# Split and reordered first transfers, more warm matmuls and new instruction orders in an adaLN transformer block

### Which function is being tuned?

```python
mod = (_silu(L0_c) @ L0_wmod).reshape(L0_c.shape[0], 6, 1, -1)
sa, ca, ga, sb, cb, gb = (mod[:, 0], mod[:, 1], mod[:, 2], mod[:, 3], mod[:, 4], mod[:, 5])
...
h = _layernorm(x, axis=-1) * (1 + ca) + sa
x = x + ga * _L0_attn_ref(h, L0_attn_Wq, L0_attn_Wk, L0_attn_Wv, L0_attn_Wo)
h = _layernorm(x, axis=-1) * (1 + cb) + sb
x = x + gb * _L0_ffn_ref(h, ...)
```

### Which lines change?

The load of `wmod` is cut in two, its first 256 columns and the rest, and each part has its own semaphore; TensorE waits for the rest only before the modulation's second part. The load of `xT` is cut in two by batch element; element 1's half moves behind `tables`, and `w_v` moves ahead of `tables`. The warm matmuls go from 14, 2 and 6 to 16, 4 and 14 at their three places. The orders of all four engines are new; each has as many letters as before.

```diff
--- before.py
+++ after.py
@@ -47,7 +47,7 @@
 UW = INNER
 ROWS = QG * DK
 
-WARM = [14, 2, 6]
+WARM = [16, 4, 14]
 
 NSB = 2
 QUAD = 4
@@ -83,18 +83,18 @@
 
 ORDER = {
     "pe": (
-        "aaaaasaasaatstbtbttvtstbbttvstbbtbtbtvtstaaataaatvstaatatatvtsatatatvtbbatabtbatvtabtbatsvabbabsbttb"
-        "bvbbtaabbtbbvsbbaasatatvtabtbavabbaaabbaaabbaabbabbaabbsbbaabbsbbttsvtbbtsvtaaatavtabbtavaabbabaabab"
-        "bbbbb"),
+        "aaaasaaasaatstbtbttvbtbstbtbtvtstbtbtstvtaaataatvtstaaatatvtstattvtatatabtbaatvatbatbavsbbbbababtsbb"
+        "btbvtbbatbabvsbbaasatatvtabtabvabbaaabbaaabababbbbaabbabsbabbabstbtsbbvtsattvtaaatvatabvbabbabbaaabb"
+        "bbabb"),
     "act": (
-        "aaaaaaeaeeeaekeebebeekeceebbbbekeceebeebkeceeeekceeaeakeceaaekeeacaaaakcaaacaeabebebbebbbbbbbbbbeeae"
-        "aeaabbaaaababaaaaabbbbababbeeebbbeebbeeeaaaabbbb"),
+        "aaaaaaeeeaeeekabebeekecbbbbeeekebeeecebkeeeeckceeeakeeceaeekeeaaakacaacaaaaceababebbebbebbbbbbbbeeae"
+        "aeaabbaaaaabbaaaabbabbbbeaabbebebebbeeeeaaabbbab"),
     "dve": (
-        "aaaammmmarmmmrmamrkmkmrkbmrkmkrmbkmmrmkmrbkmrkmbrkmkmmkmrrmkmakmrkmarkmmkmakamarkrkaakxxxxakakakxxxx"
-        "mmbrmrkbrkmbbcbrkbbbyybyybkyyyycmmarmrmkrkarckkcaaababaaaaabxxbbaxxabaxbbxxxbmbbmyyyybrmbrmkrbkmyyky"
-        "yrrmckmrckmrkarckkaacbaaaabbbbbb"),
+        "aaammmmarammmmrrakkmkbmmrmkbrmkmkmrmbkrmkmmkmbrmrkmkmkrmrkmkrakmmmrkmkrmkmmakrrkakaaaakaxxxakxakxxxm"
+        "xbrmbmmrbbkbrkbcbrkbyybyybkyyyycmmarmrkmrkarckkcaaababaaaaaxbbbxabaxxabbbxxxbbmxyybyrbmybmrmkyyyykrm"
+        "mrckrmkrmkrckrakckacbaaabbabbbab"),
     "pool": (
-        "lllnlnnnnnnnnnnnnnnnaaaannnnbbbbnnnnaaaabbnnnbbnnnnn"),
+        "nnnlnnnnlnnnlnnlnnnnaaaannnbbnbbnnnnaaaabbnbbnnnnnnn"),
 }
 
 
@@ -228,9 +228,11 @@
         mod_first, mod_rest = ps_t, ps_v
         QB, VB = [0, 1, 0, 0], [1, 1]
 
-        on_act = [("lnmats", lnmats[:], lnmats_in), ("wmod", wmod[:], wmod_in)]
-        on_sync = [("xT", xT[:], xT_in), ("w_qk", w_qk[:], qk_in), ("masks", masks[:], masks_in),
-                   ("tables", tables[:], tables_in), ("w_v", w_v[:], wv_in), ("qks", qks[:], qks_in)]
+        on_act = [("lnmats", lnmats[:], lnmats_in), ("wmod_first", wmod[:, 0:2 * D], wmod_in[:, 0:2 * D]),
+                  ("wmod_rest", wmod[:, 2 * D:], wmod_in[:, 2 * D:])]
+        on_sync = [("xT0", xT[:, 0, :], xT_in[:, 0, :]), ("w_qk", w_qk[:], qk_in), ("masks", masks[:], masks_in),
+                   ("w_v", w_v[:], wv_in), ("tables", tables[:], tables_in), ("xT1", xT[:, 1, :], xT_in[:, 1, :]),
+                   ("qks", qks[:], qks_in)]
         later = [("w_oa", w_oa[:], wo_a_in), ("w_qkv", w_qkv[:], wqkv_in),
                  ("w_ol", w_ol[:], wo_l_in), ("cols", cols[:], cols_in), ("w_1", w_1[:], w1_in), ("w_2", w_2[:], w2_in)]
         L = {n: sem(f"loaded_{n}") for n, _, _ in on_act + on_sync + later}
@@ -486,7 +488,7 @@
                 need("ln_sq", s, n + 1)
                 mm(var[:, 0:T], mean, sq[s][:], start=True, stop=True).then_inc(S["ln_var"][s], 1)
                 if (s, n) == (0, 0):
-                    pe.wait_ge(L["wmod"], 16)
+                    pe.wait_ge(L["wmod_first"], 16)
                     pe.wait_ge(setup, 5)
                     modulation(mod_first, (0, 1))
                     warm(WARM[2])
@@ -496,7 +498,7 @@
                 if s:
                     need("v_sb", 0, 2 * NT)
                 pe.wait_ge(L["lnmats"], 16)
-                pe.wait_ge(L["xT"], 16)
+                pe.wait_ge(L[f"xT{s}"], 16)
                 yield from ln(s, 0, xT[:, s, :])
                 need("ln_h", s, 1)
                 pe.wait_ge(L["w_qk"], 16)
@@ -505,6 +507,7 @@
                        ).then_inc(S["qk_ps"][s], 1)
                     yield
                 if s == 0:
+                    pe.wait_ge(L["wmod_rest"], 16)
                     modulation(mod_rest, range(2, 6))
                     yield
```

### What does the profiler show before the change?

One profiled execution on the slowest core, in us unless ns is written; L12 is line 12 of the kernel. 1 busy time (PEld: TensorE's weight loads), 2 busy tenths in 40 slices (PEclk: granted clock), 3 DMA queues, 4 the chain that ended last, 5 costly groups with the idle time before them and its releaser, 6 DMA issues.

```text
span 185.8 us, 3816 instructions; the slowest of 8 cores (181.4 to 185.8 us)
## 1 busy us (share of the span) xinstructions
PE 159.8 (86%) x1266; PEld 108.8 (59%) x1266; DVE 130.9 (70%) x494; ACT 125.8 (68%) x402; POOL 56.0 (30%) x82
## 2 busy tenths in 40 slices
PE   6699969899999999987969769989998677988863
PEld 4474545547755658764548457645646566876641
DVE  0127897686489677969799962754989988886462
ACT  2334999976797974397853963479779874743763
POOL 0060775463633350224321350002022442440000
PEclk9855999999999999999999987999999978999999
DMA  6998600000000002000020000000200200000000
GB/s 135 270 318 310 229 4 0 0 0 4 0 5 0 0 2 60 2 0 5 0 56 4 0 0 0 4 0 2 56 2 0 60 0 0 4 0 4 2 28 28
DMA packets 2963, 7.39 MB, mean 40 GB/s; under 512 B 512, under 2 KB 1280, under 8 KB 2816
## 3 DMA queue, kind: packets, MB, share of 16 engines
q1 hardware_dynamic: 2656, 6.63, 11.8%
q10 hardware_dynamic: 288, 0.53, 1.2%
HBM read 5.84 MB, written 0.26 MB: 33 GB/s over the span
## 4 chain that ended last, share of the span: by engine, by line
PE 52%; DVE 27%; ACT 9%; issue 4%; DMA 4%; POOL 2%; ACTq 0%; DVEq 0%; POOLq 0%
PE ps_t L433 9%; PE ps_v L453 6%; PE ps_d L553 6%; DVE prob_local L803 5%; PE ps_d L536 5%; DVE rot L924 4%; PE ps_d L597 4%; PE ps_s L402 4%; PE ps_d L519 4%; DMA wmod<-in_wmod 4%; PE ps_v L473 3%; PE ps_s L418 3%; DVE probT L823 3%; DVE rot L270 3%; DVE prob_causal L788 2%
## 5 line engine op out<-in xcount | busy, mean ns | idle before, releaser
L630 ACT ACTIVATE prob_causal<-prob_causal,nmx_causal 128x128 f32<-128x128 f32 x64 | 28.3, 448 | 8.1 <-DVE nmx_causal L788 8.0
L345 POOL TENSOR_TENSOR prob_causal<-prob_causal,inv_causal 128x256 f32<-128x256 f32 (+1 forms) x32 | 25.7, 826 | 25.8 <-DVE inv_causal L830 25.8
L823 DVE COPY probT<-ps_t 128x384 f32<-128x384 f32 (+1 forms) x40 | 24.2, 605 | 12.1 <-PE ps_t L433 11.9
L638 ACT ACTIVATE prob_local<-prob_local,nmx_local 128x128 f32<-128x128 f32 x64 | 24.8, 393 | 3.7 <-DVE nmx_local L803 3.6
L351 POOL TENSOR_TENSOR prob_local<-prob_local,inv_local 128x512 f32<-128x512 f32 x16 | 16.6, 1039 | 34.3 <-DVE inv_local L834 34.3
L553 PE MATMUL ps_d<-w_qkv,hs 128*128 128x512 f32 x48 | 23.9, 608 | 0.4 <-ACT raw L695 0.3
L361 POOL TENSOR_TENSOR raw<-raw,rn 128x256 f32<-128x256 f32 x16 | 9.5, 612 | 39.5 <-DVE rn L911 39.5
L803 DVE CUSTOM_DVE_ANT_0 prob_local<-ps_s,masks,rn 128x128 f32<-128x128 f32 x64 | 18.3, 343 | 2.5 <-PE ps_s L418 2.4
L433 PE MATMUL ps_t<-tables,prob_causal 128*128 128x128 f32 x96 | 16.6, 282 | 2.4 <-DVE probT L823 2.4
L433 PEld LDWEIGHTS ps_t<-tables,prob_causal 128*128 128x128 f32 x96 | 10.7, 140 | 13.3 <-issue 11.2
L578 PE MATMUL ps_d<-tables,rot 128*128 128x128 f32 x64 | 15.1, 277 | 3.4 <-DVE rot L270 3.2
(11 more groups left out here) (110 smaller groups left out, 344.4 us busy)
## 6 DMA issues: line engine op xcount, KB each, us to landing
w_qkv<-in_wqkv SPq DMA_DIRECT2D x1, 1536.0 KB, 13.8
vl<-vl SPq DMA_DIRECT2D x8, 128.0 KB, 2.3
w<-in_w SPq DMA_DIRECT2D x1, 768.0 KB, 15.8
w_v<-in_wv SPq DMA_DIRECT2D x1, 512.0 KB, 7.8
w_oa<-in_wo_a SPq DMA_DIRECT2D x1, 512.0 KB, 9.6
w_ol<-in_wo_l SPq DMA_DIRECT2D x1, 512.0 KB, 14.8
wmod<-in_wmod ACTq DMA_DIRECT2D x1, 384.0 KB, 6.6
w<-in_w SPq DMA_DIRECT2D x1, 384.0 KB, 16.0
```

What stands on the lines that cost most here:

```text
L345: last = nc.gpsimd.tensor_tensor(p, p, inv[0][:, two, t:t + 1].broadcast_to(p.shape), ALU.mult)
L630: A(p[:, cols], p[:, cols], ACT.Exp, scale=-1.0, bias=nmx[0][:, slot, t:t + 1], accum_out=sums[0][:, slot, t:t + 1]).then_inc(exped, 1)
L638: A(p[:, cols], p[:, cols], ACT.Exp, scale=-1.0, bias=nmx[1][:, slot, b:b + 1], accum_out=sums[1][:, slot, b:b + 1]).then_inc(exped, 1)
L823: V_.tensor_copy(probT[m][:, i % NPT[m], :], ps_t[:, 0:n]).then_inc(kept, 1)
```

### How long did it take before?

| What | us |
|---|---|
| Median of 3 runs | 186.87 (186.70 to 187.47) |
| The profiled execution's own time | 187.58 |
| Its span on the slowest core, core 1 | 185.8 |
| Its spans on cores 0 to 7 | 184.3, 185.8, 184.3, 183.6, 181.9, 181.4, 184.6, 185.0 |
| Mean granted clock of TensorE on cores 0 to 7, share of full speed | 0.963, 0.953, 0.960, 0.963, 0.978, 0.991, 0.963, 0.979 |
| Busy on core 1: TensorE, VectorE, ScalarE, GpSimd | 159.8, 130.9, 125.8, 56.0 |
| First scores matmul starts on core 1 | 13.81 |

### Faster or slower?

The edit saved 3.7% of the run time.

The changed kernel took 180.08 us (median of 4 runs, 180.04 to 180.14), the kernel before 187.09 us beside it. The ratio is 0.9626, with a 95% interval of 0.9603 to 0.9649: 7 us or 3.7% faster. The profiled execution took 180.14 us; its cores had spans of 178.2, 178.3, 176.9, 176.2, 176.3, 176.3, 178.3 and 175.9 us, at mean granted clocks of 0.990 to 1.000.

What follows compares the result with a forecast made beforehand. It took the slowest core, up to first scores, as held by one transfer, then half-clock TensorE. Gains of 1.7 and 3 us, less a third of the first and 0.5, made about 4: 182.7 us, between 179.8 and 186.2.

Steps and rivals of the forecast that it cites:

- The modulation no longer holds the layer norm: At the start, a smaller first wmod load has the modulation done by 7.4 us, leaving only rstd: 1.5 to 2 us.
- The clock is worth 3 us at the end: From about 8 to 17 us TensorE on most cores runs at 0.50; keeping full clock saves about 3 us at the end.
- the first term: Shorter wait for wmod before the layer norm's product, put at 1.7 us, about a third of it not passed on.
- Warm matmuls fit into idle time: Ahead of the products, fourteen warm matmuls run where TensorE idles, about 1.7 us at full clock, ending near layer norm readiness.
- One core of eight may still fall: Anywhere in the span, one core may still lose its clock, late or early, and the slowest counts: some 0.5 us off.
- The new orders follow an earlier start; I give them no gain: The four engines' new orders of work only adapt to the earlier start: zero gain counted.
- The terms of the sum: Start gains of 1.7 and 3 us, less about a third of the first and some 0.5 us: about 4 us.

### Why was the prediction right in direction and short in size?

The forecast was 182.7 us, 4.2 us less than before; the changed kernel took 180.08 us, 7 us less. Two causes of about the same size bring this, and the forecast had only the first.

Half of the gain is the start. On the slowest core wmod landed at 7.82 us and TensorE then ran at 0.50 of its clock up to about 18 us. In the changed kernel the layer norm's product starts at 8.02 us instead of 9.38, the clock stays at 1.00, and the first contexts come at 23.5 us instead of 27.4. With the old orders put back into the changed kernel it took 183.82 us against 187.17 before, a ratio of 0.9799, so that the start brings 3.4 us by the medians and 3.8 by the ratio.

The other half is the new orders. Putting the old ones back cost 3.7 us (180.08 to 183.82; 3.2 by the ratios to the kernel before), with transfers and warm matmuls as changed. On two cores that held the full clock for the whole span, one with the old orders and one with the new, the last local scores start at 152.0 and 147.8 us and the spans end at 179.1 and 176.2. The last rotary products are made earlier on VectorE, at 144.1 instead of 149.5 us, so that TensorE does not idle ahead of them. That is 3 us of the two cores' schedules, read from the traces; which of the four orders brings it was not tried. The rest goes with fewer late falls of the clock: the slowest core of the four runs that were compared, with the old orders, ended at 180.3 to 182.1 us at clocks of 0.978 to 0.989, that of the changed kernel at 178.2 to 178.3 at 0.990. In the profiles of the four kernels with the old orders 28 of 32 cores had less than full clock somewhere between 90 and 150 us, in those of the four with the new orders none of 32. Why was not tested.

Point by point:

- The modulation no longer holds the layer norm (estimated 1.5 to 2 us): right in mechanism, and a little large. The product started 1.36 us earlier. The modulation was done at 7.76 us, not by 7.4. rstd was to come 0.4 us sooner and came 0.16 later, at 7.92 us instead of 7.76, because the added warm matmuls, 16 ahead of the layer norm's first matmuls and 4 ahead of its second, hold these back on TensorE. With the old counts beside the changed transfers it came at 7.06 us on the same core.
- The clock is worth 3 us at the end, read from the two cores that had kept or soon regained it (181.9 and 181.4 us): near in size, in part by luck. Together with the first term, 3.9 us were gained on the slowest core up to the first contexts, which leaves the clock some 2.5, and the start as a whole brought 3.4 us of time with the old orders. The core that ended at 181.9 us had lost its clock twice later on; in other executions of the kernel before, cores that held it throughout ended at 179.4 us at best, about what one did with the new start and the old orders (179.1).
- Warm matmuls fit into idle time (fourteen in 1.7 us): they took 1.69 and ended 0.1 us before the products. What was not right is that they were counted with what holds the clock. With the old 14, 2 and 6 beside the changed transfers the kernel took 179.89 us, and no core fell at the start. Beside the old transfers and the new orders they do matter, 185.77 us without the added ones and 182.76 with them.
- One core of eight may still fall, 0.5 us: too small. It fell late on cores 0, 1 and 6, which ended at 178.2 to 178.3 us where the others ended at 175.9 to 176.9, about 2 us; and the slowest core of every one of the four runs was one at 0.990. The kernel before paid for such falls too, so this term hides in the difference.
- "The new orders follow an earlier start; I give them no gain": this is the step that failed. They brought 3.2 to 3.7 us. The terms of the sum, all of the start, add up to 3.6 us, where the forecast took off 4.2; the start brought 3.4 to 3.8. The sign was there: core 4 of the kernel before had kept its clock at the start and still ended at 181.9 us, so what it lost in its late stages, to the schedule and to two late falls of the clock, could not come back with a better start.
- The parts do not add up. The transfers alone took 184.72 us (2.2 us less than before), the orders alone 185.77 (1.4 less), both together 179.89 (7.3 less). On a cold core the new orders reach the first contexts at 28.8 us instead of 27.4, and on a warm one at about the same time as the old (22.7 to 23.8 us against 23.0 to 23.9). The metric is also a maximum over eight cores: cutting wmod alone left four cores warm at the start and the time at 186.85 us.

On core 1 of the kernel before, TensorE idled for 1.07 us ahead of the modulation and was then granted 0.50. The Trainium skill says in "TensorE: Matmul & The Clock Gate", Part 1, that the granted clock follows how busy TensorE has been. The traces agree only in part: with the changed transfers and the old warm matmuls, TensorE idled for 0.97 us ahead of the query and key products and kept 1.00. The same part says that the moment of the change varies between runs of one kernel. Between cores this trace agrees: under the same program, cores 1 and 3 of the kernel before were at 0.50 from 8 to 12 us, core 0 at 0.62 and core 4 at 1.00.

### What carries over to other kernels?

Before a change to the start of a kernel is costed, look for a core in the trace that already has that start: it shows what the start is worth at the end, and what the rest of the change must bring by itself. Look at that core's clock up to its end first, for a later fall spoils the comparison. Fixed orders of work are a change of their own and not an adjustment to another one; find the late stage where the last dependent work is waited for, and read there whether the new order makes it sooner. Where the slowest of eight cores counts, a cure that works on four of them can be worth nothing, as it was here. Beside the new orders, shortening the wait did better (179.89 us) than filling it (182.76 us).

### What did the runs show of the hardware?

- The granted clock in the rows can miss a fall. In the kernel with wmod alone split, core 4 has 1.00 from 8 to 15 us, yet its query and key products took 2.08 us, which is what they take at 0.50; at full clock they take 1.13. Core 7 of the kernel before is such a case (1.00 from 8 to 15 us, products of 2.07 us). The duration of a known matmul is the surer sign. The Trainium skill warns of this in "TensorE: Matmul & The Clock Gate", Part 1, under "Seeing it yourself": the clock's trace events have been seen to be unreliable.
- The clock also fell in late stages on single cores, for a few us each time: on core 4 of the kernel before it was 0.50 from about 106 to 109 us and from about 147 to 150. In the changed kernel such a core ended at 178.2 to 178.3 us beside 175.9 to 176.9, so that one late fall cost about 2 us there.
- A transfer's size goes with the landing time of what is loaded beside it on the other queue. lnmats, unchanged at 131 KB, landed 2.7 to 3.7 us after its issue with half of xT first on SyncE's queue (four kernels of eight cores, mean 3.1), and 3.1 to 4.2 us with all of it (four kernels, mean 3.6). On core 1 the first third of wmod landed after 4.4 us, the whole after 6.6.
